# Plain fp32 for chunks 0 and 2 through W2 in the first expert layer, and the normalised x in the last residual

**Trace summary.** How to read it: one execution, slowest core, us unless ns; L and a number is a source line. 1 busy time by engine, 2 the same in 40 slices (tenths; PEclk the granted TensorE clock), 3 DMA queues, 4 the chain that set the end, 5 groups by cost and what they waited for, 6 DMA issues and landing times.

```text
span 301.9 us, 3690 instructions
## 1 busy us (share of the span) xinstructions
PE 266.4 (88%) x1145; PEld 195.1 (65%) x1145; DVE 220.0 (73%) x478; ACT 176.0 (58%) x304; POOL 119.9 (40%) x104
## 2 busy tenths in 40 slices
PE   2968679958999989989899979969799999999994
PEld 1757456726777756757678747636578776777782
DVE  3599794799689777999696798659644766575643
ACT  3327346864747587764976745723856565566552
POOL 0227570435132102554343481748134533556440
PEclk9999855997999999999999997999999999999999
DMA  7822430011000000031012010000000000010001
GB/s 218 271 69 72 140 107 15 0 53 54 0 0 0 3 0 0 0 104 54 2 53 54 0 52 0 2 0 0 2 0 2 0 0 2 0 35 2 2 0 35
DMA packets 11774, 10.60 MB, mean 35 GB/s; under 512 B 907, under 2 KB 9177, under 8 KB 11755
## 3 DMA queue, kind: packets, MB, share of 16 engines
q1 hardware_dynamic: 11586, 10.29, 11.4%
q10 hardware_dynamic: 169, 0.09, 0.1%
HBM read 9.85 MB, written 0.52 MB: 34 GB/s over the span
## 4 chain that ended last, share of the span: by engine, by line
PE 59%; DVE 26%; ACT 6%; issue 5%; POOL 2%; DMA 1%; SPq 0%; DVEq 0%; ACTq 0%
PE bank L390 14%; PE bank L392 12%; PE bank L391 12%; PE bank L386 5%; DVE hlo L1143 4%; DVE xn L937 3%; PE bank L529 3%; DVE Kb L1091 2%; PE bank L505 2%; PE bank L678 2%; PE bank L620 2%; DVE hhi L1141 2%; DVE prodbuf L1133 2%; DVE stats L926 1%; ACT hf L854 1%
## 5 line engine op out<-in xcount | busy, mean ns | idle before, releaser
L1143 DVE TENSOR_TENSOR hlo<-hf,hhi 128x512 fp32r<-128x512 f32 x64 | 54.1, 858 | 11.0 <-ACT hf L854 9.9
L854 ACT ACTIVATE hf<-bank,vcols 128x512 f32<-128x512 f32 x64 | 43.4, 691 | 10.0 <-DVE hlo L1143 8.6
L390 PE MATMUL bank<-hhi,wd_hi 128*128 128x512 f32 x100 | 42.6, 426 | 6.2 <-DVE hlo L1143 5.6
L336 POOL TENSOR_TENSOR accT<-accT,prodbuf 128x512 f32<-128x512 f32 x16 | 21.4, 1334 | 60.7 <-DVE prodbuf L1133 60.5
L1161 DVE TENSOR_TENSOR hf<-bank,prodbuf 128x512 f32<-128x512 f32 x36 | 24.8, 690 | 28.2 <-ACT prodbuf L881 28.1
L392 PE MATMUL bank<-hhi,wd_lo 128*128 128x512 f32 x100 | 39.7, 397 | 0.0
L391 PE MATMUL bank<-hlo,wd_hi 128*128 128x512 f32 x100 | 39.6, 396 | 0.0
L370 POOL TENSOR_TENSOR hlo<-hf,hhi 128x512 fp32r<-128x512 f32 x17 | 22.3, 1313 | 42.4 <-ACT hhi L887 42.4
L390 PE MATMUL bank<-xhi,wa_hi 128*128 128x512 f32 x72 | 33.9, 471 | 1.1 <-ACT hf L854 0.9
L392 PE MATMUL bank<-xhi,wa_lo 128*128 128x512 f32 x72 | 29.7, 412 | 0.0
L391 PE MATMUL bank<-xlo,wa_hi 128*128 128x512 f32 x72 | 29.6, 411 | 0.0
(11 more groups left out here) (171 smaller groups left out, 532.9 us busy)
## 6 DMA issues: line engine op xcount, KB each, us to landing
a_in<-in_gate_up_w SPq DMA_DIRECT2D x9, 256.0 KB, 2.6
a_in<-in_w SPq DMA_DIRECT2D x8, 256.0 KB, 2.9
b_in<-in_w SPq DMA_DIRECT2D x8, 256.0 KB, 3.8
b_in<-in_down_w SPq DMA_DIRECT2D x9, 128.0 KB, 2.6
cst<-in_const SPq DMA_DIRECT2D x1, 652.0 KB, 6.7
X<-in_x SPq DMA_DIRECT2D x2, 256.0 KB, 3.8
accT<-in_attn_w SPq DMA_DIRECT2D x2, 256.0 KB, 4.2
out<-X SPq DMA_DIRECT2D x4, 128.0 KB, 1.8
```

Source lines behind the costliest of these rows:

```text
L336: pool.tensor_tensor(accT[:, b, :], accT[:, b, :], prod[j % 2][:, :], ALU.add).then_inc(s["accum_done"], 1)
L390: pe.matmul(dst, w[0], x[0], start=start, stop=False, skip_group_check=True)
L854: act.activation(hf[u % NHF][:, :], bank[u % 2][:, :], ACT.Gelu, bias=bias).then_inc(s["gelu_done"], 1)
L1143: dve.tensor_tensor(hlo[u % NH][:, :], hf[u % NHF][:, :], hhi[u % NH][:, :].bitcast(F32), ALU.subtract)\
```

**Starting point.**

| | before |
|---|---|
| three runs, us | 303.88, 304.20, 306.55 |
| median, us | 304.2 |
| profiled execution: span, us | 301.9 (its own time is not recorded) |
| PE busy | 266.4 us, 88% |
| VectorE (DVE) busy | 220.0 us, 73% |
| ScalarE (ACT) busy | 176.0 us, 58% |
| GpSimd (POOL) busy | 119.9 us, 40% |
| chain that ended last | PE 59%, DVE 26%, ACT 6%, issue 5% |

**Reference program.**

```python
# first expert layer: 8 experts, 128 -> 512 -> 128, all tokens through all experts, two kept by the weights
h = gelu(einsum('td,edh->eth', xf, W1) + b1, approximate=False)
expert_out = einsum('eth,ehd->etd', h, W2) + b2
out = einsum('etd,te->td', expert_out, weights)
...
# second expert layer (gated, 8 routed and 1 shared, 128 -> 256 -> 128)
def _L1_ffn_ref(hidden_states, ...):
    normed = _layernorm(hidden_states, ln_w, ln_b)
    ...
    return hidden_states + moe_out
...
x = x + tanh(g_ffn[1]) * _L1_ffn_ref(_layernorm(x), ...)
```

**Change tried.** In the first expert layer an even unit's `down` is one plain fp32 matmul of hf with the raw half of W2; ScalarE makes one gelu there and VectorE nothing. Odd units stay as they were. W2's even chunks are loaded by a DMA of their own into `w2f` and are not split; the split buffers are half as wide. hf has four buffers instead of two, in both expert layers. In the last residual, X * (1 + tanh g) is replaced by X + tanh(g) * norm(X): a second column of rstd (the norm of the norm) goes to the second expert layer, and `ahead` moves from the second expert layer's loop to right behind the norm it belongs to, with three small operations and four of 128x128 in place of one of 128x512.

```diff
-NHF = 2
+NHF = 4
+HALF = CH0 // 2
@@ loads
-                    sp.dma_start(d[:, :].rearrange("p (k d) -> p k d", k=CH0),
-                                 w2[i].rearrange("(k p) d -> p k d", p=P)).then_inc(r, 16)
+                    rows = w2[i].rearrange("(k h p) d -> p h k d", p=P, h=2)
+                    sp.dma_start(d[:, :].rearrange("p (k d) -> p k d", k=HALF), rows[:, 1]).then_inc(r, 16)
+                    sp.dma_start(w2f[i][:, :, :], rows[:, 0]).then_inc(r, 16)
@@ GpSimd
-                pool.tensor_tensor(rstd[:, :], veps[:, :], K("power", TB), ALU.pow).then_inc(s["rstd_done"], 1)
+                pool.tensor_tensor(flat(rstd[:, :, :]), flat(veps[:, :, :]), K("power", 2 * TB), ALU.pow).then_inc(s["rstd_done"], 1)
@@ TensorE
             def down(u):
-                j, c = u // CH0, u % CH0
-                pe.wait_ge(s["lo_done"], u + 1)
+                j, c, k = u // CH0, u % CH0, u // 2
                 if c == 0:
                     pe.wait_ge(s["wb_done"], j + 1)
-                mm3(bank[2 + j % 2][:, :], [p[:, c * C:(c + 1) * C] for p in wd[j % NE]],
-                    (hhi[u % NH][:, :], hlo[u % NH][:, :]), c == 0, c == CH0 - 1).then_inc(s["down_done"], 1)
+                if u % 2 == 0:
+                    pe.wait_ge(s["gelu_done"], u + 1)
+                    pe.matmul(bank[2 + j % 2][:, :], w2f[j % NE][:, c // 2, :], hf[u % NHF][:, :], start=c == 0, stop=False,
+                              skip_group_check=True).then_inc(s["down_done"], 1)
+                else:
+                    pe.wait_ge(s["lo_done"], k + 1)
+                    mm3(bank[2 + j % 2][:, :], [p[:, c // 2 * C:(c // 2 + 1) * C] for p in wd[j % NE]],
+                        (hhi[k % NH][:, :], hlo[k % NH][:, :]), False, c == CH0 - 1).then_inc(s["down_done"], 1)
@@ ScalarE
-                if u % 2 == 0:
-                    if u >= NH:
-                        act.wait_ge(s["down_done"], u - NH + 1)
-                    act.activation(hhi[u % NH][:, :], bank[u % 2][:, :], ACT.Gelu, bias=bias)
                 if u >= NHF:
-                    act.wait_ge(s["lo_done"], u - NHF + 1)
+                    if u % 2 == 0:
+                        act.wait_ge(s["down_done"], u - NHF + 1)
+                    else:
+                        act.wait_ge(s["lo_done"], (u - NHF) // 2 + 1)
@@ VectorE
-                dve.tensor_scalar(veps[:, :], mv[:, :, 1], EPS, None, ALU.add).then_inc(s["veps_done"], 1)
+                dve.tensor_scalar(veps[:, 1, :], mv[:, :, 1], 1 + EPS, EPS * EPS, ALU.mult, ALU.add).then_inc(s["veps_done"], 1)
+                dve.tensor_scalar(veps[:, 0, :], mv[:, :, 1], EPS, None, ALU.add).then_inc(s["veps_done"], 1)
...
+                if twice:
+                    ahead(b)
+            def ahead(b):
+                link(dve.tensor_scalar(gain[:, 0, :], rstd[:, 0, :], tg[:, 3:4], None, ALU.mult))
+                dve.tensor_tensor(gain[:, 1, :], gain[:, 0, :], mv[:, :, 0], ALU.mult)
+                link(dve.tensor_scalar(rstd[:, 0, :], gain[:, 0, :], 1.0, None, ALU.add))
+                for t in range(TB):
+                    last = dve.tensor_scalar(X[:, b, t, :], X[:, b, t, :], rstd[:, 0, t:t + 1], gain[:, 1, t:t + 1],
+                                             ALU.mult, ALU.subtract)
+                last.then_inc(s["ahead_done"], 1)
...
             for u in range(2 * U0):
-                dve.wait_ge(s["gelu_done"], u + 1)
                 if u % 2:
-                    if u >= NH:
-                        dve.wait_ge(s["down_done"], u - NH + 1)
-                    dve.tensor_copy(hhi[u % NH][:, :], hf[u % NHF][:, :]).then_inc(s["hi_done"], 1)
-                    dve.wait_ge(s["hi_done"], u // 2 + 1)
-                dve.tensor_tensor(hlo[u % NH][:, :], hf[u % NHF][:, :], hhi[u % NH][:, :].bitcast(F32), ALU.subtract)\
-                   .then_inc(s["lo_done"], 1)
+                    k = u // 2
+                    dve.wait_ge(s["gelu_done"], u + 1)
+                    if k >= NH:
+                        dve.wait_ge(s["down_done"], 2 * (k - NH) + 2)
+                    dve.tensor_copy(hhi[k % NH][:, :], hf[u % NHF][:, :]).then_inc(s["hi_done"], 1)
+                    dve.wait_ge(s["hi_done"], k + 1)
+                    dve.tensor_tensor(hlo[k % NH][:, :], hf[u % NHF][:, :], hhi[k % NH][:, :].bitcast(F32), ALU.subtract)\
+                       .then_inc(s["lo_done"], 1)
...
-            def ahead(b):
-                xb = flat(X[:, b, :, :])
-                dve.scalar_tensor_tensor(xb, xb, tg[:, 3:4], xb, ALU.mult, ALU.add).then_inc(s["ahead_done"], 1)
```

More of the change, by code:

```diff
@@ L35 @@
 AT, _n = {}, 0
-for _name, _w in (("ident", P), ("ones", P), ("heads", P), ("hmask", H), ("rank", NE), ("power", TB), ("parts", 2),
+for _name, _w in (("ident", P), ("ones", P), ("heads", P), ("hmask", H), ("rank", NE), ("power", 2 * TB), ("parts", 2),
                   ("pick", SCORES), ("vmask", SCH * VW), ("spread", NE * P)):
@@ L74, in constants @@
     a[:, AT["rank"]:AT["rank"] + NE] = NE - np.arange(NE)
-    a[:, AT["power"]:AT["power"] + TB] = -0.5
+    a[:, AT["power"]:AT["power"] + 2 * TB] = -0.5
     a[0:2, AT["parts"]:AT["parts"] + 2] = [[0, -1], [1, 1]]
@@ L162, in build @@
         mv = sb("mv", [P, TB, 2])
-        veps = sb("veps", [P, TB])
-        rstd = sb("rstd", [P, TB])
+        veps = sb("veps", [P, 2, TB])
+        rstd = sb("rstd", [P, 2, TB])
+        gain = sb("gain", [P, 2, TB])
         xn = sb("xn", [P, TB, C])
@@ L205, in build @@
         a_in = [sb(f"a_in{i}", [P, HID]) for i in range(NRAW)]
-        b_in = [sb(f"b_in{i}", [P, CH0 * C]) for i in range(NRAW)]
+        b_in = [sb(f"b_in{i}", [P, CH1 * C]) for i in range(NRAW)]
         wa = [[sb(f"wa_{p}{i}", [P, HID], F32R) for p in ("hi", "lo")] for i in range(NE + 1)]
-        wd = [[sb(f"wd_{p}{i}", [P, CH0 * C if i < NE else CH1 * C], F32R) for p in ("hi", "lo")] for i in range(NE + 1)]
+        wd = [[sb(f"wd_{p}{i}", [P, CH1 * C], F32R) for p in ("hi", "lo")] for i in range(NE + 1)]
+        w2f = [sb(f"w2f{i}", [P, HALF, C]) for i in range(NE)]
         xhi = sb("xhi", [P, B, T], F32R)
@@ L234, in loaded @@
         def loaded(i):
-            return 32 * (i // NRAW + 1)
+            return sum(48 if n < NE else 32 for n in range(i % NRAW, i + 1, NRAW))
         block = stack.enter_context(nc.Block())
@@ L285, in _ @@
                     sp.dma_start(a[:, :], w1[i]).then_inc(r, 16)
-                    sp.dma_start(d[:, :].rearrange("p (k d) -> p k d", k=CH0),
-                                 w2[i].rearrange("(k p) d -> p k d", p=P)).then_inc(r, 16)
+                    rows = w2[i].rearrange("(k h p) d -> p h k d", p=P, h=2)
+                    sp.dma_start(d[:, :].rearrange("p (k d) -> p k d", k=HALF), rows[:, 1]).then_inc(r, 16)
+                    sp.dma_start(w2f[i][:, :, :], rows[:, 0]).then_inc(r, 16)
                 else:
                     sp.dma_start(a[:, :], gate_up_w[i - NE]).then_inc(r, 16)
-                    sp.dma_start(d[:, 0:CH1 * C].rearrange("p (k d) -> p k d", k=CH1),
+                    sp.dma_start(d[:, :].rearrange("p (k d) -> p k d", k=CH1),
                                  down_w[i - NE].rearrange("(k p) d -> p k d", p=P)).then_inc(r, 16)
@@ L304, in power @@
             def power(n):
-                pool.wait_ge(s["veps_done"], n + 1)
-                pool.tensor_tensor(rstd[:, :], veps[:, :], K("power", TB), ALU.pow).then_inc(s["rstd_done"], 1)
+                pool.wait_ge(s["veps_done"], 2 * (n + 1))
+                pool.tensor_tensor(flat(rstd[:, :, :]), flat(veps[:, :, :]), K("power", 2 * TB), ALU.pow).then_inc(s["rstd_done"], 1)
             def rest0(e):
@@ L930, in layer_stats @@
                 link(last)
-                dve.tensor_scalar(veps[:, :], mv[:, :, 1], EPS, None, ALU.add).then_inc(s["veps_done"], 1)
+                dve.tensor_scalar(veps[:, 1, :], mv[:, :, 1], 1 + EPS, EPS * EPS, ALU.mult, ALU.add).then_inc(s["veps_done"], 1)
+                dve.tensor_scalar(veps[:, 0, :], mv[:, :, 1], EPS, None, ALU.add).then_inc(s["veps_done"], 1)
             def normalise(n):
                 b = n // 2 % B
+                twice = n >= 2 * B and n % 2 == 1
                 dve.wait_ge(s["rstd_done"], n + 1)
                 for t in range(TB):
-                    last = dve.tensor_scalar(xn[:, t, :], X[:, b, t, :], mv[:, t, 0:1], rstd[:, t:t + 1],
+                    last = dve.tensor_scalar(xn[:, t, :], X[:, b, t, :], mv[:, t, 0:1], rstd[:, int(twice), t:t + 1],
                                              ALU.subtract, ALU.mult)
                 last.then_inc(s["xn_done"], 1)
+                if twice:
[8 more added lines that the diff above has]
+                last.then_inc(s["ahead_done"], 1)
             xdone = [0]
@@ L1196, in _ @@
                     steps(3, v + 0.5, own)
-                if v == U1 + 1:
-                    ahead(0)
                 if v == U1 + 2:
                     finish(0)
-                if v == U1 + 5:
-                    ahead(1)
```

**Effect.** Slower: a run takes 0.53% more time than it did.

| | before | after |
|---|---|---|
| runs, us: median (lowest to highest) | 304.23 (303.16 to 306.55), 20 runs | 306.51 (303.58 to 308.38), 20 runs |
| ratio of the means, after / before, 95% interval | | 1.0053 (1.0031 to 1.0075) |
| profiled execution: its own time, span, us | not recorded, 301.9 | 305.79, 303.9 |
| PE, DVE, ACT, POOL busy, us | 266.4, 220.0, 176.0, 119.9 | 270.1, 198.5, 156.4, 116.8 |

The account below looks back on a forecast made before the run. It took PE's fp32r matmuls to bound most of the first expert layer, with VectorE setting the pace between such runs. 304.2 + 5.4 - 7.25 + 0.9 = 303.25, about 303.2 us, range 298 to 308.5.

Parts of the forecast that it names:

- the net gain: First expert layer: 7.25 us of PE idle time returned, against 5.4 us more on PE for plain fp32 products.
- the residual's price: Behind two norms: moved `ahead` and longer power on GpSimd cost 0.9 us, mostly covered; four such operations had taken 2.91.
- PE's price for plain fp32: First expert layer: 0.86 us against 0.69 for a split product, 0.17 more for each of 32 units, 5.4 us.
- What comes back: Three stretches where VectorE is fullest: nearly all of PE's idle 3.78, 1.50 and 1.97 us returns, 7.25 together.
- The strongest way to slower: Norm, softmax and routing chains set PE's gaps, not hlo; nothing comes back, 312.5 us; slower had chance 0.24.

**Why the prediction was wrong.**

The kernel went from 304.2 to 306.5 us by the medians (ratio of the means 1.0053, 1.0031 to 1.0075); 303.2 us had been forecast, a slight gain. The range of 298 to 308.5 us held the time, but the sign was wrong. The cause of the outcome: the new last residual costs about 8 us, and the fp32 part (the plain products, the work that they spare VectorE and ScalarE, and the four hf buffers) gives back about 7 us. Each part was run alone: with the fp32 part alone the kernel took 298.0 us (ratio 0.9774, 0.9739 to 0.981), with the residual's part alone 312.4 us (1.0262, 1.0221 to 1.0303). The two hardly touch each other: by the ratios the fp32 part is worth 6.9 us without the new residual and 6.4 us with it. That the time came within 1% of the forecast was luck: the net gain was put 5 us too low (1.85 us, and 7 measured) and the residual's price 7 us too low (0.9 us, and 8 measured), and the two errors nearly cancel.

- *The step that failed: "0.9 us for the moved residual operations and the longer power", with the rest covered because VectorE is relieved.* It was 8 us (7.4 us by the medians, 312.4 against 305.0 us). The traces show four places. The power over eight columns takes 1.65 us in place of 1.02, in front of norms for which PE waits. In the last norm the delay of 0.65 us also pushed the xn operations under a GpSimd subtraction, where they took 2.13 us in place of 1.11, and PE waited 2.19 us in place of 0.50. `ahead` (the operations that make X + tanh(g) * norm(X)), behind the first norm of the second expert layer, held VectorE for 4.2 us; PE stood idle 2.87 us there, and its granted clock was 0.66 in the 5 us from 180 us on, where with the fp32 part alone it stood idle 0.49 us and kept 1.00. (The kernel before had 0.66 there too: the fp32 part's gain at this place is lost again.) And `ahead` is seven operations in place of one wherever it stands. How the 8 us divide among the four was not isolated. The four large operations had been priced from a row of the trace, 2.91 us, and then written off as covered because VectorE had been relieved. VectorE was relieved on average (220 to 198 us), but not there: from 170 to 185 us it was busy 14.30 of 15 us after, 14.52 before. The next down product's hlo still stood behind `ahead` in VectorE's order.

- *PE's price for plain fp32, 0.17 us a unit and 5.4 us in all.* The price on PE was right: 0.86 us for a plain product in the chain, and with three fp32r matmuls put in its place PE's busy time between 85 and 167 us fell by 0.16 us a product. The total was too high, since PE is not the limit all the time: the kernel then took 1.1% less, some 3.5 us, and even between 85 and 167 us only 2.1 us for 19 products, 0.11 us each. The Trainium skill, "FP8 and Floating Point Precision", section "TensorE Precision Notes", has true fp32 as four passes through the array; the trace agrees, 0.86 us against 0.23 us for one fp32r matmul.

- *What comes back, 7.25 us, PE's idle time in three windows where VectorE is fullest.* Right in kind and too low in size. The fp32 part alone gained 7 us net of PE's price, and the sum had 7.25 less 5.4, which is 1.85. By the traces, 3.1 us of it came before the second of the six residual sums (the operations that add a stage's result to X; this one is at 86 us), and 2.2 us between the fourth and the fifth of them (169 to 194 us); in between, the price was just paid back (0.5 us). In the three windows themselves PE still idles 3.14 us with the fp32 part alone, so that 4.1 of the 7.25 us came back there. What the sum left out is that PE's clock falls behind a gap: it was 0.89 from 65 to 70 us, 0.76 from 70 to 75 us and 0.66 from 180 to 185 us before, and 1.00 in all three with the fp32 part alone. By these rows that is some 3.4 us, an estimate (5 us times the missing share of the clock, added up) that no run isolates: over the whole execution the mean clock was no higher (0.954, and 0.959 before), since with the fp32 part alone it was 0.84 in the first 30 us, which cost nothing (the first residual sum starts at 30.61 us, before at 30.71). The first window was also set late: from 60 to 75 us VectorE was busy 14.79 us and PE idle 4.89, from 65 to 80 us 12.54 and 3.78. How much of the gain comes from fewer subtractions, fewer gelus or the four hf buffers is not shown, since they were not run apart.

- *The strongest way to slower had PE's gaps untouched, 312.5 us.* It was the wrong rival: with the fp32 part alone gaps closed and the time fell to 298.0 us, and in the kernel after new ones opened at the norms. That the residual's part alone took 312.4 us is chance: all products are split there, and no plain fp32 is paid for.

Settled is that the power and the place of `ahead` make up most of the residual's price: with the power over four columns and `ahead` back in the second expert layer's loop, the same computation took 301.0 us (ratio 0.9858, 0.9811 to 0.9905). Either alone did little: the narrow power gave 305.1 us (ratio 1.0001) and the late `ahead` 305.9 us (1.002, not clear of noise from 1.0053), against 306.5. In the trace of each, PE's granted clock fell behind a gap again, between 180 and 190 us with the narrow power and between 195 and 200 us with the late `ahead`, in a stretch that was longer than in the kernel after. How much of the 8 us is lower clock was not isolated. The 3 us still left to the kernel with the fp32 part alone (2.6 us by the ratios) lie mostly in the last stretch, which is 2.5 us longer with the late `ahead`, four operations of 128x128 and three small ones, than with the single one of 128x512; PE's waits behind the two of them, 1.16 and 0.49 us, are 1.65 us of that.

**What to carry to other kernels.**

Relief of an engine counts in the stretch where the new work is put, and that is read from a window of some 15 us there, not from the engine's total: VectorE lost 21 us in all and was as full as before at the first of the two places where `ahead` was put. A small operation in front of a norm for which the main engine waits is paid, and can be paid twice if it pushes the next operation into another engine's traffic: here 0.65 us of delay became 1.7 us more of PE's waiting. When a change has two independent parts, price and test them apart: here 7 us of gain hid behind 8 us of loss, and a total near the forecast hid two wrong terms.

**What the runs showed of the hardware.**

- GpSimd's power grows with its few columns: 1.02 us for 128x4 and 1.65 us for 128x8.
- A VectorE operation can be held for about the length of a GpSimd operation beside it, even a very small one: one of 128x4 took 1.25 us beside a GpSimd addition of 1.27 us, and 0.22 us where GpSimd was idle; four of 128x128 took 1.11 us alone and 2.13 us beside a GpSimd subtraction. Not every one is: with the fp32 part alone, a product with one operand in PSUM (wb, at 247.21 us) took 0.68 us in the midst of a GpSimd subtraction of 1.30 us. The Trainium skill, "GPSIMD Engine Reference", section "Specifications", says that GpSimd shares its SBUF interfaces with VectorE, with contention for VectorE's two-port modes and two-input operations from SBUF. The trace agrees that there is contention; in which mode VectorE ran the operations that were held, it does not show.
- A gap of PE can cost twice. In the kernel after, PE was busy 2.13 of 5 us, and had a granted clock of 0.66 in the next 5 us. It doesn't always: 2.58 of 5 us at 195 to 200 us was followed by full speed, while 2.81 of 5 us in the kernel with `ahead` put back in the later loop was followed by 0.61. Executions of that kernel differed with it: 302.5 us at a mean clock of 0.977, 306.5 us at 0.941. In the kernel after the order is not as clear: 304.9 us at 0.949, 307.5 us at 0.966.
